# Two batches' normalisations inside the rounds of cross attention, and per-layer preparations inside the passes

## The edit

- The norms of a pair of batches run inside the next round of cross attention: statistics in step 5, the first norm, scale, bias, residual and the second statistics in step 6, the second norm in step 7, which writes `x` and `ybuf` (before, ScalarE copied it). The last pair follows the rounds.
- The first layer's Wqkv is loaded at once into `w_raw`, which lies on the second slot of `wl`, and each round splits one chunk. For this the buffers are placed anew.
- The rotary tables are made ahead of the rounds. The input loads of the first two batches wait for those batches alone.
- `between` is gone: the first pass of the run-in and every eighth after it (`turn`) load and split W1 inside, and ScalarE copies the layer's vectors in every pass.

The diff, cut to its core:

```diff
-def passes(eng, body, between=None, ending=None):
-    for t in range(2):
-        body(t)
-    if between is None and ending is None:
+def passes(eng, body, turn=None, ending=None):
+    body(0)
+    if turn is None:
+        body(1)
         with eng.Fori(2, PASSES) as t:
             body(t)
-    elif between is None:
-        with eng.Fori(2, PASSES - LPASS + 2) as t:
-            body(t)
     else:
+        turn(1)
         with eng.Fori(0, LAYERS - 1) as l:
-            between(l)
-            with eng.Fori(0, LPASS) as g:
+            with eng.Fori(0, LPASS - 1) as g:
                 body(l * LPASS + (g + 2))
-        between(LAYERS - 1)
-    body = body if ending is None else ending
-    if between is not None or ending is not None:
+            turn(l * LPASS + (LPASS + 1))
+        body = body if ending is None else ending
         with eng.Fori(0, LPASS - 2) as g:
 ...
+        sb("apart", [P, APART])
+        xin3 = sb("xin3", [P, 2, D])
+        with nc.sbuf_tensor("below", [P, 3 * LPASS * WCH], F32), nc.sbuf_tensor("w_raw", [P, LPASS, WCH], F32) as w_raw:
+            pass
+        wh = sb("wh", [P, 2, LPASS, WCH], F32R)
+        wl = sb("wl", [P, 2, LPASS, WCH], F32R)
+        wh_t, wl_t = (w[:, :, :, :].rearrange("p i q n -> p i (q n)").rearrange("p i (s n) -> p i s n", n=HW)
+                      for w in (wh, wl))
+        rot_tab = sb("rot_tab", [P, LAYERS, 2, 2, DH])
 ...
-            load_wq(0)
+            sp.dma_start(w_raw[:, :, :], t["w_qkv_chunks"][0:LPASS, :, :].rearrange("q p n -> p q n")
+                         ).then_inc(ld_wq0, 16)
+            load_wq(LPASS)
 ...
-            sp.wait_ge(u_const, N_CONST)
-            for c in range(1, LPASS + 1):
-                sp.wait_ge(wq_split, c)
-                load_wq(c)
-            sp.wait_ge(ln_out, LN_FF)
 ...
+            sp.wait_ge(ln_out, LN_POST2 + 4)
             for b in range(2):
                 load_x(b, b)
             for b in range(2):
                 sp.wait_ge(x3_ps, b + 1)
                 load_x(b + 2, b)
+            sp.wait_ge(u_const, N_CONST)
+            sp.wait_ge(ln_out, LN_FF)
 ...
+                if k == 5 and not isinstance(i, int):
+                    rsqrt_of(i * 2 + (LN_POST2 - 1))
+                if k == 6 and not isinstance(i, int):
+                    rsqrt_of(i * 2 + LN_POST2)
+                if k == 7:
+                    first_low(i)
 ...
+            def first_low(c):
+                pool.wait_ge(wq_hi, c + 1)
+                of = lambda w: w[:, 0, at_batch(c, 1), :].rearrange("p o n -> p (o n)")
+                pool.tensor_tensor(of(wl), w_raw[:, at_batch(c, 1), :].rearrange("p o n -> p (o n)"), of(wh).bitcast(F32), ALU.subtract).then_inc(wq_split, 1)
+            pool.wait_ge(g_z, GROUPS)
+            pool.memset(xin3[0:1, :, 64:128], 0.0).then_inc(u_const, 1)
+            pool.wait_ge(ld_tab, 16 * N_LD_TAB)
+            for l in range(LAYERS):
+                for c in range(2):
+                    pool.tensor_tensor(rot_tab[:, l, c, :, :], rot_cs[:, c, :, :], qks_all[:, l, :, :], ALU.mult
+                                       ).then_inc(tab_done, 1)
             quarter_steps(pool, body2, Phase2().at_wo)
 ...
+            rsqrt_of(LN_FF - 1)
+            pool.wait_ge(y_out, CREDIT + B)
             for b in range(2):
                 pool.wait_ge(ld_ctx[b], 16 * (OUTER + 1))
+            pool.memset(v3[:, :, :, :, DH:DH + 1], 1.0).then_inc(u_const, 1)
+            rsqrt_of(LN_FF)
             pool.memset(vw[:], 0.0).then_inc(u_const, 1)
-            pool.memset(v3[:, :, :, :, DH:DH + 1], 1.0).then_inc(u_const, 1)
-            pool.memset(xin3[0:1, :, 64:128], 0.0).then_inc(u_const, 1)
-            with pool.Fori(0, QUARTERS) as q:
-                rsqrt_of(q * 2 + (LN_POST2 + 1))
-                split_wq(q * 2, 0, q * 2)
-                rsqrt_of(q * 2 + (LN_POST2 + 2))
-                split_wq(q * 2 + 1, 0, q * 2 + 1)
-            pool.wait_ge(ld_tab, 16 * N_LD_TAB)
 ...
+            def split_w1(p):
+                pool.wait_ge(w1_hi, (p >> 3) + 1)
+                pool.tensor_tensor(w1l[:, :], w1st[:, :], w1h[:, :].bitcast(F32), ALU.subtract).then_inc(w1_split, 1)
 ...
-            def between(l):
-                pool.wait_ge(w1_hi, l + 1)
-                pool.tensor_tensor(w1l[:, :], w1st[:, :], w1h[:, :].bitcast(F32), ALU.subtract).then_inc(w1_split, 1)
-            for l in range(LAYERS):
-                for c in range(2):
-                    pool.tensor_tensor(rot_tab[:, l, c, :, :], rot_cs[:, c, :, :], qks_all[:, l, :, :], ALU.mult
-                                       ).then_inc(tab_done, 1)
 ...
+                if k == 5 and not isinstance(i, int):
+                    norm2_y(i)
+                if k == 6 and not isinstance(i, int):
+                    norm2_z(i)
+                if k == 7 and not isinstance(i, int):
+                    norm2_x(i)
+            def stats2(count, src, eps):
+                for j in range(PAIR):
+                    ins = dve.bn_stats(lnstat[:, j, :], src(j))
+                ins.then_inc(ln_stats, 1)
+                dve.wait_ge(ln_stats, count)
+                dve.sem_inc(dve_go, 1)
+                for j in range(PAIR):
+                    ins = dve.bn_aggr(lnmv[:, j, :], lnstat[:, j, :])
+                ins.then_inc(ln_mv, 1)
+                dve.wait_ge(ln_mv, count)
+                dve.tensor_scalar(lnvar[:, :].unsqueeze(2), lnmv[:, :, 1:2], eps, None, ALU.add
+                                  ).then_inc(ln_var, 1)
+            def norm2_y(i):
+                dve.wait_ge(y_done, i * 2 + CREDIT)
+                dve.sem_inc(dve_go, 1)
+                stats2(i * 2 + (LN_POST2 - 1), lambda j: ybuf[:, at_batch(i * 2 - (2 - j), 1), :].rearrange("p o d -> p (o d)"),
+                       1e-6)
+            def norm2_z(i):
+                dve.wait_ge(ln_rs, i * 2 + (LN_POST2 - 1))
+                dve.sem_inc(dve_go, 1)
+                for j in range(PAIR):
+                    ins = dve.tensor_scalar(lnx[:, j, :], ybuf[:, at_batch(i * 2 - (2 - j), 1), :].rearrange("p o d -> p (o d)"),
+                                            lnmv[:, j, 0:1], lnrs[:, j:j + 1], ALU.subtract, ALU.mult)
+                ins.then_inc(ln_out, 1)
+                two = lnx[:, 0:PAIR, :]
+                dve.wait_ge(ln_out, i * 2 + (LN_POST2 - 1))
+                dve.tensor_tensor(two, two, lns2[:, :].unsqueeze(1).to_broadcast([P, PAIR, D]), ALU.mult).then_inc(post2, 1)
+                dve.wait_ge(post2, i * 3 - 2)
+                dve.tensor_tensor(two, two, lnb2[:, :].unsqueeze(1).to_broadcast([P, PAIR, D]), ALU.add).then_inc(post2, 1)
+                dve.wait_ge(post2, i * 3 - 1)
+                dve.sem_inc(dve_go, 1)
+                dve.tensor_tensor(lnz[:, 0:PAIR, :], two, x[:, at_batch(i * 2 - 2, PAIR), :], ALU.add).then_inc(post2, 1)
+                dve.wait_ge(post2, i * 3)
+                stats2(i * 2 + LN_POST2, zg, 1e-5)
+            def norm2_x(i):
+                dve.wait_ge(ln_rs, i * 2 + LN_POST2)
+                dve.sem_inc(dve_go, 1)
+                for j in range(PAIR):
+                    b = at_batch(i * 2 - (2 - j), 1)
+                    for to in (ybuf, x):
+                        ins = dve.tensor_scalar(to[:, b, :].rearrange("p o d -> p (o d)"), lnz[:, j, :],
+                                                lnmv[:, j, 0:1], lnrs[:, j:j + 1], ALU.subtract, ALU.mult)
+                ins.then_inc(ln_out, 1)
 ...
-            dve.wait_ge(y_done, CREDIT + B)
-            yg = lambda g: (lambda j: ybuf[:, bass.ds(g * G + j, 1), :].rearrange("p o d -> p (o d)"))
-            def scale_bias(g, count):
-                dve.wait_ge(ln_out, count)
-                dve.tensor_tensor(lnx[:, :, :], lnx[:, :, :], lns2[:, :].unsqueeze(1).to_broadcast([P, G, D]),
-                                  ALU.mult).then_inc(post2, 1)
-                dve.wait_ge(post2, g * 3 + 1)
-                dve.tensor_tensor(lnx[:, :, :], lnx[:, :, :], lnb2[:, :].unsqueeze(1).to_broadcast([P, G, D]),
-                                  ALU.add).then_inc(post2, 1)
-            def residual2(g):
-                dve.wait_ge(post2, g * 3 + 2)
-                dve.wait_ge(ln_out, g * 2 + (LN_POST2 + 1))
-                dve.tensor_tensor(lnz[:, :, :], lnx[:, :, :], x[:, bass.ds(g * G, G), :], ALU.add
-                                  ).then_inc(post2, 1)
-                dve.wait_ge(post2, g * 3 + 3)
-            norm(LN_POST2 + 1, yg(0), ng, 1e-6)
-            scale_bias(0, LN_POST2 + 1)
-            with dve.Fori(1, GROUPS) as g:
-                norm_stats(g * 2 + LN_POST2, yg(g), 1e-6)
-                residual2(g - 1)
-                norm_apply(g * 2 + LN_POST2, yg(g), ng)
-                norm_stats(g * 2 + (LN_POST2 + 1), zg, 1e-5)
-                scale_bias(g, g * 2 + LN_POST2)
-                norm_apply(g * 2 + (LN_POST2 + 1), zg, xg(g - 1))
-            residual2(GROUPS - 1)
```

(161 more changed lines are left out.)

## The program it belongs to

```python
x = layernorm(x + attn(x))                 # attn holds its own residual
x = layernorm(x + xattn(x, ctx))           # xattn ends with a layer norm of its own
x = layernorm(x + ffn(x))                  # the stack below

# xattn, per batch: 16 heads of 64, 77 context tokens and one null key
out = softmax(q @ k.T / 8) @ v @ Wout
out = (out - mean) * rsqrt(var + 1e-6) * ln_scale + ln_bias
# the stack: six layers
x = x + local_attention(rotary(l2norm(x @ Wq)), rotary(l2norm(x @ Wk)), x @ Wv) @ Wo   # x shifted by a token
x = x + (a * gelu(gate)) @ W2 + b2         # a, gate = layernorm(shifted x) @ W1 + b1
```

## Where the time went without the edit

| what | us |
|---|---|
| time, median of 3 runs (2061.8 to 2063.75) | 2062.14 |
| the profiled execution, its time / its span | 2060.89 / 2058.7 |
| busy in the span: TensorE, VectorE, ScalarE, GpSimd | 1888.3, 1565.0, 1444.8, 1169.2 |
| last matmuls of cross attention start / first projection of the passes starts | 380.47 / 428.83 |
| in the 210 us from 140 (cross attention): TensorE, VectorE, ScalarE, GpSimd busy | 208.32, 99.00, 119.59, 36.26 |
| in the 450 us from 550 (passes): the same | 441.38, 381.41, 357.79, 305.40 |
| powers by GpSimd after cross attention, 8, mean of one | 1.148 |
| the window buffer's memset / the rotary tables' 12 products, both GpSimd | 1.84 / 5.00 |

### One profiled run, no edit

The page is one execution under the profiler, slowest core; times in us unless marked ns, Lnnn a source line. Parts: engine busy times, 40 slices in busy tenths (PEclk is TensorE's granted clock), DMA queues, the critical chain, the costliest instruction groups (busy, mean ns, idle before and its releaser), DMA issues.

```text
span 2058.7 us, 94810 instructions
## 1 busy us (share of the span) xinstructions
PE 1888.3 (92%) x35512; PEld 1552.7 (75%) x35512; DVE 1565.0 (76%) x3109; ACT 1444.8 (70%) x3337; POOL 1169.2 (57%) x1212
## 2 busy tenths in 40 slices
PE   4599999368999999999999999999999999999995
PEld 3488888346788878788788878788887878877774
DVE  4544444666888888888888888888888888888884
ACT  1255555355787878887787888788787878877773
POOL 1011111365666676766667676766767676676762
PEclk9799999779999999999999999999999999999998
DMA  4000000023232232223232322323233322323231
GB/s 129 4 6 5 5 3 4 20 55 76 67 76 67 73 78 71 72 67 76 68 81 68 74 72 68 81 69 75 66 74 78 73 71 68 75 65 77 68 75 35
DMA packets 178597, 125.43 MB, mean 61 GB/s; under 512 B 67477, under 2 KB 177278, under 8 KB 178302
## 3 DMA queue, kind: packets, MB, share of 16 engines
q1 hardware_dynamic: 178558, 124.93, 24.5%
HBM read 24.66 MB, written 1.05 MB: 12 GB/s over the span
## 4 chain that ended last, share of the span: by engine, by line
PE 61%; DVE 16%; issue 12%; ACT 3%; POOL 1%; DVEq 1%; DMA 0%; ACTq 0%; POOLq 0%; SPq 0%
PE psum L1661 7%; PE psum L1663 6%; PE psum L1749 6%; PE psum L1662 6%; DVE rt L1016 5%; PE psum L1686 5%; PE psum L1732 4%; PE psum L1708 4%; PE psum L1740 4%; PE psum L1780 4%; DVE lnx L1093 3%; PE psum L1612 3%; PE psum L1619 2%; DVE ssq L1024 2%; PE psum L1719 2%
## 5 line engine op out<-in xcount | busy, mean ns | idle before, releaser
L732 POOL TENSOR_TENSOR ra<-rt 128x512 f32<-128x512 f32 x384 | 492.4, 1282 | 431.4 <-DVE rt L1016 431.3
L1016 DVE TENSOR_TENSOR rt<-psum,rot_tab 128x1024 f32<-128x1024 f32 x384 | 468.0, 1219 | 127.9 <-ACT sq L1339 126.6
L740 POOL TENSOR_TENSOR qks<-ra,rn 128x512 f32<-128x512 f32 x384 | 393.0, 1045 | 69.0 <-ACT rn L1380 64.2
L1661 PE MATMUL psum<-wh,xTh 128*128 (+1 forms) x576 | 281.4, 489 | 7.6 <-DVE rt L1016 6.1
L1024 DVE TENSOR_REDUCE ssq<-sq 128x8 f32<-128x512 f32 x384 | 259.1, 675 | 0.0
L1339 ACT ACTIVATE sq<-psum 128x512 f32<-128x512 f32 x384 | 229.6, 598 | 28.4 <-PE psum L1663 22.5
L1686 PE MATMUL psum<-ident,qks 128*128 128x128 f32 x1536 | 237.8, 278 | 1.4 <-POOL qks L740 1.3
L1344 ACT ACTIVATE qkT<-psum 128x512 f32<-128x512 f32 x384 | 231.8, 604 | 3.0 <-PE psum L1686 2.7
L1663 PE MATMUL psum<-wh,xTl 128*128 (+1 forms) x576 | 230.3, 400 | 0.0
L1662 PE MATMUL psum<-wl,xTh 128*128 (+1 forms) x576 | 228.0, 396 | 0.0
L1749 PE MATMUL psum<-wo,oT 128*128 (+1 forms) x1536 | 218.2, 285 | 7.9 <-issue 1.4
(11 more groups left out here) (164 smaller groups left out, 4095.4 us busy)
## 6 DMA issues: line engine op xcount, KB each, us to landing
vw<-v SPq DMA_DIRECT2D x1152, 65.0 KB, 2.0
vw<-v SPq DMA_DIRECT2D x384, 32.5 KB, 1.9
wst<-in_w_qkv_chunks SPq DMA_DIRECT2D x57, 192.0 KB, 2.4
xin<-x SPq DMA_DIRECT2D x100, 32.0 KB
xin<-x SPq DMA_DIRECT2D x100, 31.8 KB
wo<-in_w_o_chunks SPq DMA_DIRECT2D x48, 64.0 KB, 2.0
lnz<-x SPq DMA_DIRECT2D x96, 31.8 KB
wkv<-in_L_xattn_Wkv SPq DMA_DIRECT2D x1, 2048.0 KB, 10.7
```

What stands on the lines that cost most here:

```text
L732: pool.tensor_tensor(halves(ra[:, ab, :]), halves(rt[:, ab, 0, :]), halves(rt[:, ab, 1, :])[:, :, ::-1, :], ALU.add).then_inc(add_done, 1)
L740: pool.tensor_tensor(qks[:, ab, :].rearrange("p (g d) -> p g d", d=DH), ra[:, ab, :].rearrange("p (g d) -> p g d", d=DH), rn[:, ab, :].uns ...
L1016: dve.tensor_tensor(rt[:, ab, :, :].rearrange("p c (a h d) -> p c a h d", h=HQ, d=DH), qk_bank.rearrange("p (a h d) -> p a h d", h=HQ, d=D ...
L1661: pe.matmul(ps, xh, whi, start=True, stop=False)
```

## Expected

The prediction took the passes to be bound by TensorE, about 98% busy there, and TensorE to stand still for 44.27 us before them. Its sum was 2062.1 - 37 - 9 + 13 = 2029 us, range 2014 to 2046.

## Measured

Slower: a run takes 1.1% more time than it did.

The change made the kernel slower by 1.1%: 2085.94 us (median of 4 runs, 2083.94 to 2089.34) against 2061.97 (4 runs, 2058.04 to 2063.75), a ratio of 1.0114 with a 95% interval of 1.0099 to 1.0129. The profiled execution took 2083.94 us, its span is 2082.1. Three of TensorE's rows cut it into stages: the first transposition of cross attention's input, the last product with its output weights, and the first projection of the passes.

The account below looks back on a forecast made before the run.

Parts of the forecast that it names:

- The work inside the rounds of cross attention: Seven rounds with some 6 us of VectorE work each: plus 11, and plus 2 for ScalarE's split and longer code.
- VectorE's delay: In the rounds, VectorE's middle part brings row sums and scaled rows to TensorE about 1.5 us late: plus 11 us.
- The stop between cross attention and the passes: Only the last pair is left to normalise, about 8.5 us; first projection at 391 to 392 instead of 428.83: minus 37.
- The turns of the layers: At six turns per layer, ScalarE's wait before splitting W1 goes (TensorE stands 11.8 us in all): minus 9 us.
- The rotary tables ahead of the rounds: The tables (5.0 us) are gone from the stop between cross attention and the passes.
- The strongest way to a slower kernel: VectorE behind every round, TensorE stalled 4 us or more, clock drops, passes half a microsecond longer: 60 against 46, about 2076.
- The 0.03 for any slower kernel: Whole kernel: chance 0.03 of being slower, beside 0.95 for faster by over 0.2% and 0.02 for within 0.2%.

Follow-up runs that it names:

- the first three experiments: Changed kernel with one GpSimd edit each: both powers behind the next scaling, 2039.56 us; second power alone, 2059.58 us; rotary tables spread over round 0, 2085.21 us.
- the last: Changed kernel with VectorE's pair work cut into pieces, the first three in steps 5, 6 and 7 where VectorE waits, second power in step 7: 2029.4 us.

## Afterwards

### Why the prediction was wrong

The forecast was 2029 us, faster by 33; the kernel took 2085.94, slower by 24. The main cause is the place of two short instructions in GpSimd's program: with these alone moved, the kernel took 2039.56 us.

- **The work inside the rounds of cross attention**: foretold at +13 (11 for VectorE's part in seven rounds, 2 for the split on ScalarE and the longer code), it cost 58.8 (290.20 to 349.03 us). This is the step that failed. The prediction asked only whether VectorE's pieces fit into VectorE's own waits. It has no term for the two powers per round, by which GpSimd raises a variance to -1/2. In the trace each power waits for a variance that VectorE makes at the end of its step, and stands in GpSimd's program ahead of the scaling of softmax rows whose reciprocals are ready by then. TensorE waited up to 1.89 us behind the first power and 3.88 behind the second, 38.7 us more than before in all. The other 20.0 are the same matmuls at a lower granted clock behind these waits (0.52 for six microseconds in one round). Moving the two powers behind the next scaling, with nothing else changed, brought cross attention to 304.56 us and the kernel to 2039.56, so their place cost 44.5 of the 58.8 us.
- **VectorE's delay**, the mechanism that the prediction did have, is real and about the size foretold: 14.4 us were left with the powers moved, 12.0 of them one wait of 1.7 us in each round. It reached TensorE through ScalarE's copy of the values, and not through the scaled rows as foretold. Cutting the work into pieces that stand where VectorE waits anyway, with the first power back in its place, took 10.0 of the 14.4 (cross attention 294.61 us, kernel 2029.4). That this is the forecast's number is chance: within the rounds 4.4 us were left of the 13, and linear attention took 4.9 more than before, for which the forecast had no term.
- **The stop between cross attention and the passes**: foretold to shrink by 37 us, it shrank by 37.2 (48.36 to 11.18). The number is right, and so is the main reason: only the last pair of batches is normalised there. The end of the way is not as foretold, and there the agreement is luck. The forecast ended with the pair's four applications (1.77 us) and put the memset of the window buffer (1.84) beside them; its terms add up to about 7.9 us, where it says 8.5. In the trace the first projection does not wait for the applications. It waits for GpSimd, which after the second power does the memset (1.83) and only then the low part of the first input, ready to be made since 450.75; the projection starts at 458.25. Whether the stop shrinks further with the memset elsewhere was not tried.
- **The turns of the layers**, where W1 was split between the passes: foretold at -9. The profile after is shorter in the passes by 6.0 us, of which 2.9 are the same matmuls in less of TensorE's time (1557.01 and 1554.12 us). Five profiles of the changed kernel and its variants lie between 1623.3 and 1628.5 against 1629.9 in the one of before, so the gain is 1 to 7 us. TensorE's wait behind the split of W1 (11.8 us) fell to 1.7; over half of that came back in longer waits for VectorE's weighted output (5.2 to 11.0).
- **The rotary tables ahead of the rounds**: they were counted only as gone from the stop. In their new place they run beside VectorE's last four applications of linear attention's norm, which took 5.90 us instead of 1.11, so that cross attention starts 4.8 us later. Spreading them over the first round brought the four to 1.79 us and the start from 98.04 to 93.84 us. Another 3.0 us of a later start came with a lower granted clock from 27 to 32 us, whose cause stays open.
- The strongest way to a slower kernel was foretold at 2076: waits of 4 us or more in every round with a fall of the clock, and every pass half a microsecond longer. The waits (5.0 to 5.8 us per round) and the clock came, from GpSimd's order rather than from VectorE falling behind; the passes did not get longer. The 0.03 for any slower kernel rested on sums that follow VectorE through a round, and GpSimd not at all.

### What to carry to other kernels

A piece of work that two engines hand to and fro has to be placed in both programs. GpSimd took its program in order here: while it waited for a late variance, scalings whose reciprocals were ready started 2.3 and 4.3 us late, though the engine was idle for most of that time. Write down, for each instruction that is put in, what is ready behind it at the time when its own wait ends. And where a helping engine is moved to run beside another one, look at what that other one does in those microseconds.

### What the runs showed of the hardware

- VectorE's four tensor_scalar applications (128x128, float32) took 1.11 us with GpSimd idle, 1.79 beside two of GpSimd's products of two tensors and 5.90 beside twelve of them (4.97 us). Beside the twelve the first application alone took 5.13 us, to 0.08 behind the end of the last product, and the other three 0.33 each: VectorE didn't get on between one product and the next. The Trainium skill, page "SBUF — State Buffer", section "Who interferes with whom", states that the two engines share a pair of ports as an exclusive lock and that tensor_scalar can take it; the trace agrees with the 5.13, though no run here shows the lock itself.
- The granted clock in the first stage differed before and after the change with nothing in TensorE's rows up to then to show for it. From 27 to 32 us it was 1.00 in the profile of before, 0.50 in those of the changed kernel and of the first three experiments, and 0.72 in that of the last. In that window the DMA engines were 0.52 to 0.73 busy with the changed kernel's loads and 0.00 before. Whether the larger load of weights at the start plays a part was not tried, so these 3.0 us stay open.
- The granted clock fell behind short waits that come back, and not each time. With only the first power in the way no wait of TensorE in the rounds was longer than 1.9 us, yet the same 2399 matmuls took 294.14 us of its time against 285.53 before. With both powers moved a wait of 1.7 us stood in each of the seven rounds; the step with it took 7.75 us in one round and 6.1 in five.
